# Second attention of a two-layer transformer kernel: another order of stack copies, mask products behind the score products, own rows summed in the projection's banks

**Profile.** How to read it: one execution, slowest core, us unless ns; L and a number is a source line. 1 busy time by engine, 2 the same in 40 slices (tenths; PEclk the granted TensorE clock), 3 DMA queues, 4 the chain that set the end, 5 groups by cost and what they waited for, 6 DMA issues and landing times.

```text
span 256.6 us, 4445 instructions; the slowest of 8 cores (249.3 to 256.6 us)
## 1 busy us (share of the span) xinstructions
PE 233.3 (91%) x1568; PEld 169.4 (66%) x1568; DVE 177.6 (69%) x410; ACT 135.7 (53%) x392; POOL 116.5 (45%) x120
## 2 busy tenths in 40 slices
PE   7979997999999999999999899999959999977591
PEld 2648674676666666566676699988746767655391
DVE  1392799858977898989949577697663356812944
ACT  2351657265646464646451946665533567652493
POOL 0000136563976868686950013011999996020200
PEclk9995999999999999999999999999997999979998
DMA  7999806604040000070000000000000000000001
GB/s 171 222 277 376 304 20 230 266 0 163 3 165 0 3 3 0 0 284 4 0 4 0 1 3 0 3 0 0 3 0 3 0 1 3 0 4 0 0 3 41
DMA packets 5318, 16.39 MB, mean 64 GB/s; under 512 B 816, under 2 KB 1712, under 8 KB 4656
## 3 DMA queue, kind: packets, MB, share of 16 engines
q1 hardware_dynamic: 4720, 12.95, 15.9%
q0 software_dynamic: 432, 3.15, 3.4%
q10 hardware_dynamic: 144, 0.01, 0.1%
HBM read 15.84 MB, written 0.26 MB: 63 GB/s over the span
## 4 chain that ended last, share of the span: by engine, by line
PE 71%; ACT 7%; issue 7%; DVE 5%; DMA 4%; SPq 2%; POOL 2%; POOLq 1%; DVEq 0%; ACTq 0%
PE banks L667 13%; PE banks L814 8%; PE banks L700 7%; PE banks L682 7%; DMA late<-in_wqT 4%; PE banks L829 4%; ACT arena_r L1062 3%; PE banks L628 3%; PE banks L719 3%; PE banks L981 3%; PE banks L870 2%; PE banks L642 2%; PE banks L711 2%; PE banks L644 2%; PE banks L646 2%
## 5 line engine op out<-in xcount | busy, mean ns | idle before, releaser
L509 POOL TENSOR_TENSOR arena<-arena 128x128 f32<-128x128 f32 (+1 forms) x64 | 47.7, 758 | 46.5 <-DVE arena L1444 45.8
L1062 ACT ACTIVATE arena<-banks 128x512 f32<-128x512 f32 (+3 forms) x69 | 30.0, 459 | 63.8 <-PE banks L682 36.9
L667 PE MATMUL banks<-arena 128*128 128x128 f32 (+3 forms) x128 | 44.2, 442 | 0.3 <-ACT arena L1062 0.3
L1138 ACT ACTIVATE arena<-banks,arena 128x128 f32<-128x128 f32 (+1 forms) x64 | 33.7, 533 | 8.5 <-DVE arena L1427 8.5
L1427 DVE TENSOR_REDUCE arena<-banks 128x1 f32<-128x128 f32 (+1 forms) x64 | 29.5, 482 | 11.1 <-PE banks L668 10.7
L541 POOL TENSOR_TENSOR late<-late,arena 128x2048 f32<-128x2048 f32 x6 | 25.5, 4248 | 9.1 <-DVE x_tok L1356 8.8
L682 PE MATMUL banks<-consts,arena 128*128 128x128 f32 x160 | 26.3, 280 | 1.9 <-POOL arena L509 1.1
L682 PEld LDWEIGHTS banks<-consts,arena 128*128 128x128 f32 x160 | 16.8, 141 | 14.1 <-issue 7.4
L814 PE MATMUL banks<-arena_r 128*128 128x256 f32 x160 | 22.4, 285 | 1.3 <-POOL arena_r L574 1.3
L814 PEld LDWEIGHTS banks<-arena_r 128*128 128x128 f32 x160 | 20.4, 191 | 2.0 <-POOL arena_r L574 1.8
L667 PEld LDWEIGHTS banks<-arena 128*128 128x128 f32 x128 | 19.9, 191 | 1.9 <-issue 1.0
(11 more groups left out here) (164 smaller groups left out, 479.7 us busy)
## 6 DMA issues: line engine op xcount, KB each, us to landing
late<-in_owT SPq DMA_DIRECT2D x4, 512.0 KB, 14.5
late<-in_wqT SPq DMA_DIRECT2D x4, 384.0 KB, 11.2
arena<-in_wkvT SPq DMA_DIRECT2D x2, 512.0 KB, 10.3
arena_r<-in_gate_codes POOLq DMA_DIRECT2D x1, 1024.0 KB, 7.0
arena_r<-in_up_codes POOLq DMA_DIRECT2D x1, 1024.0 KB, 8.7
arena_r<-in_down_codes POOLq DMA_DIRECT2D x1, 1024.0 KB, 10.6
late<-in_fp_up SPq DMA_DIRECT2D x1, 1024.0 KB, 4.9
late<-in_fp_down SPq DMA_DIRECT2D x1, 1024.0 KB, 4.9
```

Source lines behind the costliest of these rows:

```text
L509: pool.tensor_tensor(probs_q, probs_q, weight[:, hh, q:q + 1].broadcast_to([P, PROBS[q]]), ALU.mult)\
L667: pe.matmul(to[:, o:o + wide], qT[:, hh, q * P:(q + 1) * P], kT[:, hh, 0:wide], start=True, stop=False)
L1062: copy = lambda to, src, scale=1.0: act.activation(to, src, ACT.Copy, scale=scale)
L1138: act.activation(probs_of(hh, q), scores_bank[i][:, QOFF[q]:QOFF[q] + wide], ACT.Exp, bias=nmax[:, hh, q:q + 1], scale=1.0, accum_out=psum ...
```

**Old kernel.**

| what | us |
|---|---|
| runs of the kernel before | 259.88 and 282.3 (median 271.09) |
| profiled execution, its own time | 258.38 |
| its span, slowest core (all cores 249.3 to 256.6) | 256.6 |
| TensorE busy | 233.3 (91%) |
| VectorE busy | 177.6 (69%) |
| ScalarE busy | 135.7 (53%) |
| GpSimd busy | 116.5 (45%) |

**Computes.**

```python
x = _layernorm(x + _L0_attn_ref(x, ...))       # latent attention with 16 heads, rope, causal
x = _layernorm(x + _L0_ffn_ref(x, ...))        # silu(x Wg) * (x Wu), times Wd, integer weights with scales
x = _layernorm(x + _L1_attn_ref(x, w_qkv, w_out))
x = _layernorm(x + _L1_ffn_ref(x, ...))        # weights rounded to MXFP4, gelu between

def _L1_attn_ref(x, w_qkv, w_out):             # HEADS = 16, HEAD_DIM = 16
    b, s, _ = x.shape
    qkv = (x @ w_qkv).reshape(b, s, 3, HEADS, HEAD_DIM)
    q, k, v = (qkv[:, :, 0], qkv[:, :, 1], qkv[:, :, 2])
    q = q / jnp.sqrt(jnp.float32(HEAD_DIM))
    scores = jnp.einsum('bqhd,bkhd->bhqk', q, k)
    causal_mask = jnp.arange(s)[:, None] >= jnp.arange(s)[None, :]
    scores = jnp.where(causal_mask[None, None], scores, NEG)
    attn = jax.nn.softmax(scores, axis=-1)
    out = jnp.einsum('bhqk,bkhd->bqhd', attn, v).reshape(b, s, HIDDEN)
    return out @ w_out
```

**Modification.**

- The 16 copies into the stacks are dealt out anew: ScalarE makes 11, VectorE 5 (before 8 and 8), and the products wait for the counts that this order gives. `queries_out(1)` stands ahead of `spread_queries(0)`, and the copy of the own columns of the first half goes from VectorE to ScalarE.
- In `late`, `early` and `columns` the mask products (bf16 identity times mask) follow all score products of the pair; `early` has one mask product of 512 columns in place of two of 256. The first signal of `columns` so comes behind all four score products.
- `maxima_kept` writes the two heads of pair n into query stacks 2n and 2n+1 (before: both into stack n).
- `inverses1` and `contexts1` stand one pair later, behind `maxima_kept` of the odd pair; `values_kept` stands behind `maxima_kept`.
- `own_rows` leaves pair 1 and its bank 7, and is summed in the projection's banks ahead of the projection; its copy by ScalarE and the residual sums by VectorE are gone, and the statistics and the normalisation read PSUM.
- The 8 parts of `fp4_back`: the first four at pairs 2 to 5 (before 4 to 7), the last four at pair 7 (before between and behind the statistics and normalisation of the tail).

```diff
--- before.py
+++ after.py
@@ -79,7 +79,11 @@
 AMAX_PARTS = 4
 BACK_PARTS = 4
 OFFSET_PARTS = 4
-BACK_AT = {4: (0,), 5: (1,), 6: (2,), 7: (3,)}
+BACK_AT = {2: (0,), 3: (1,), 4: (2,), 5: (3,), 7: (4, 5, 6, 7)}
+
+
+STACKS_A, STACKS_D = (5, 7, 10, 11), 5
+KEYS_COPIED, QUERIES_COPIED = (5, 6, 9, 11), 8
 NB = 2048 // BS
 ROUND = 1.5 * 2.0 ** 22
 FP4_MAX = 6.0
@@ -232,9 +236,7 @@
         self.xs_T = sem(stage + "_xs_T")
         self.xT_ready = sem(stage + "_xT_ready")
         self.own_T = sem(stage + "_own_T")
-        self.own_out = sem(stage + "_own_out")
         self.ownT_d = sem(stage + "_ownT_d")
-        self.own_kept = sem(stage + "_own_kept")
         self.q_out = sem(stage + "_q_out")
         self.k_out = sem(stage + "_k_out")
         self.v_out = sem(stage + "_v_out")
@@ -914,10 +916,10 @@
             pe.wait_ge(z.xT_ready, 2)
             keys_out(1)
             pe.wait_ge(z.q_second, 1)
+            queries_out(1)
             pe.wait_ge(z.stacks_a, 2)
             pe.wait_ge(z.stacks_d, 2)
             spread_queries(0)
-            queries_out(1)
             pe.wait_ge(z.k_second, 2)
             spread_keys(1)
             pe.wait_ge(z.stacks_a, 4)
@@ -925,22 +927,21 @@
             spread_queries(1)
 
             def own_rows():
-                pe.wait_ge(z.v_ready, 2)
+
                 for t in range(TOT):
                     for c in range(2):
-                        last = pe.matmul(bank[7][:, t * D:(t + 1) * D], selpad[:, c, :], x_tok[:, 2 * t + c, :],
-                                         start=(c == 0), stop=(c == 1))
-                last.then_inc(z.own_out, 1)
+                        pe.matmul(bank[t][:, 0:D], selpad[:, c, :], x_tok[:, 2 * t + c, :], start=(c == 0), stop=False)
 
             def late(n):
 
                 if n < HG:
-                    pe.wait_ge(z.stacks_a, 4 + n + 1)
-                    pe.wait_ge(z.stacks_d, 4 + n + 1)
+                    pe.wait_ge(z.stacks_a, STACKS_A[n])
+                    pe.wait_ge(z.stacks_d, STACKS_D)
                 if n:
                     pe.wait_ge(z.maxed, 2 * n - 1)
                 for e in range(2):
                     pe.matmul(late_rows[:, e], q_stack[:, 2 * n + e, P:2 * P], k_stack[:, n, :], start=True, stop=False)
+                for e in range(2):
                     last = pe.matmul(late_rows[:, e, 2 * P:4 * P], ident_bf, ownrow_bf, start=False, stop=True)
                 last.then_inc(z.rows_out, 1)
 
@@ -948,11 +949,11 @@
                 if n:
                     pe.wait_ge(z.maxed, 2 * n)
                 else:
-                    pe.wait_ge(z.stacks_a, 6)
+                    pe.wait_ge(z.stacks_a, KEYS_COPIED[1])
                 for e in range(2):
-                    pe.matmul(early_rows[:, e], q_stack[:, 2 * n + e, 0:P], k_stack[:, n, 0:2 * P], start=True, stop=False)
-                    last = pe.matmul(early_rows[:, e], ident_bf, ownrow_bf, start=False, stop=True)
-                last.then_inc(z.rows_out, 1)
+                    pe.matmul(early_rows[:, e], q_stack[:, 2 * n + e, 0:P], k_stack[:, n, 0:2 * P], start=(e == 0), stop=False)
+                pe.matmul(early_rows, ident_bf, ownrow_bf.unsqueeze(1).broadcast_to([P, 2, 2 * P]), start=False, stop=True)\
+                    .then_inc(z.rows_out, 1)
 
             def maxima_T(n):
 
@@ -960,7 +961,7 @@
                 if n:
                     pe.wait_ge(z.max_kept, 2 * n)
                 else:
-                    pe.wait_ge(z.stacks_a, 7)
+                    pe.wait_ge(z.stacks_a, KEYS_COPIED[2])
                     pe.wait_ge(g.cleared, 6)
                 for t in range(TOT):
                     last = pe.transpose(max_bank[:, t * P:(t + 1) * P], max_cols[:, n % 2, t, :], ident)
@@ -972,16 +973,18 @@
                 if n:
                     pe.wait_ge(z.exped, 2 * n - 1)
                 else:
-                    pe.wait_ge(z.stacks_a, 8)
-                    pe.wait_ge(z.stacks_d, 7)
-                diagonals = owncol_bf.unsqueeze(1).broadcast_to([P, 2, OWN])
-                for j, to in enumerate((front, back[:, 0], back[:, 1, :, 0:SPAN[2]], back[:, 1, :, SPAN[2]:SPAN[1]])):
+                    pe.wait_ge(z.stacks_a, KEYS_COPIED[3])
+                blocks = front, back[:, 0], back[:, 1, :, 0:SPAN[2]], back[:, 1, :, SPAN[2]:SPAN[1]]
+                for j, to in enumerate(blocks):
                     if j == 1 and n:
                         pe.wait_ge(z.exped, 2 * n)
-                    pe.matmul(to, k_stack[:, n, j * P:(j + 1) * P], q_stack[:, 2 * n:2 * n + 2, j * OWN:TO], start=True, stop=False)
-                    last = pe.matmul(to[:, :, 0:OWN], ident_bf, diagonals, start=False, stop=True)
-                    if j in (0, TT - 1):
-                        last.then_inc(z.columns_out, 1)
+                    pe.matmul(to, k_stack[:, n, j * P:(j + 1) * P], q_stack[:, 2 * n:2 * n + 2, j * OWN:TO],
+                              start=(j < TT - 1), stop=False)
+                diagonals = owncol_bf.unsqueeze(1).broadcast_to([P, 2, OWN])
+                pe.matmul(blocks[0][:, :, 0:OWN], ident_bf, diagonals, start=False, stop=True).then_inc(z.columns_out, 1)
+                for j, to in enumerate(blocks[1:], 1):
+                    last = pe.matmul(to[:, :, 0:OWN], ident_bf, diagonals, start=False, stop=(j != TT - 2))
+                last.then_inc(z.columns_out, 1)
 
             def weighted(i):
 
@@ -989,7 +992,7 @@
                 if i:
                     pe.wait_ge(z.ctx_ready, i)
                 else:
-                    pe.wait_ge(z.own_kept, 1)
+                    pe.wait_ge(z.v_ready, 2)
                 for j in range(TT):
                     for r in range(HG):
                         h = HG * i + r
@@ -1008,7 +1011,7 @@
                 if n + 1 < HN:
                     late(n + 1)
                 if n == 0:
-                    pe.wait_ge(z.stacks_d, 8)
+                    pe.wait_ge(z.stacks_a, QUERIES_COPIED)
                     values_out(0)
                 maxima_T(n)
                 if n + 1 < HN:
@@ -1019,8 +1022,6 @@
                     pe.wait_ge(z.v_ready, 1)
                     values_out(1)
                 columns(n)
-                if n == 1:
-                    own_rows()
                 if n >= 2 and n % 2 == 0:
                     sums_out(n // 2 - 1)
 
@@ -1029,12 +1030,13 @@
                 for t in range(TOT):
                     for i in groups:
                         last = pe.matmul(bank[t][:, 0:D], ctx1n[:, i, t * P:(t + 1) * P], wo1[:, i, :],
-                                         start=(i == 0), stop=(i == NG - 1))
+                                         start=False, stop=(i == NG - 1))
                     if i == NG - 1:
                         last.then_inc(z.proj_out, 1)
 
 
             pe.wait_ge(z.maxed, 2 * HN - 1)
+            own_rows()
             projected(range(NG - 2))
             weighted(NG - 1)
             projected((NG - 2,))
@@ -1044,7 +1046,6 @@
 
 
 
-            pe.wait_ge(m2.res_done, TOT)
             for t in range(TOT):
 
                 pe.wait_ge(m2.ln_done, t + 1)
@@ -1248,8 +1249,14 @@
                 copy(q_stack.rearrange("p (c r e) t -> p c r e t", c=KD, e=2)[:, :, r, :, half * P:(half + 1) * P],
                      q_spread_bank[r].rearrange("p (c e t) -> p c e t", c=KD, e=2)).then_inc(z.stacks_a, 1)
 
+            def own_kept(half):
+                act.wait_ge(z.own_T, half + 1)
+                copy(xoT[:, :, half * P:(half + 1) * P],
+                     own_bank.rearrange("p (k t) -> p k t", k=KD)[:, :, half * P:(half + 1) * P]).then_inc(z.ownT_d, 1)
+
             act.wait_ge(g.consts_rest, 16)
             inputs_kept(0)
+            own_kept(0)
             inverse_deviation(f1, 1, TT, 1)
             high_keys(0)
             high_queries(0)
@@ -1258,19 +1265,22 @@
             keys_stacked(0, 0)
             keys_stacked(0, 1)
             high_keys(1)
+            high_queries(1)
+            queries_stacked(0, 0)
             queries_stacked(0, 2)
-            queries_stacked(0, 3)
-            high_queries(1)
             keys_stacked(1, 0)
             keys_stacked(1, 1)
+            queries_stacked(1, 1)
+            queries_stacked(1, 3)
             keys_stacked(1, 2)
+            queries_stacked(1, 2)
             keys_stacked(1, 3)
 
             def maxima_kept(n):
                 act.wait_ge(z.max_T, n + 1)
                 for e in range(2):
                     of = slice(STACK * e + MAX_ROW, STACK * e + MAX_ROW + 2)
-                    copy(q_stack[of, n, :], max_bank[of, :]).then_inc(z.max_kept, 1)
+                    copy(q_stack[of, 2 * n + e, :], max_bank[of, :]).then_inc(z.max_kept, 1)
 
             def exps1(n):
                 at = 2 * n % HALVES
@@ -1295,19 +1305,14 @@
                 act.activation(inverse1, log_sums, ACT.Exp, scale=-1.0).then_inc(z.inverted, 1)
 
             for n in range(HN):
-                if n == 0:
-                    values_kept(0)
```

(50 more changed lines are left out.)

**Outcome.** Faster: a run takes 3.9% less time than it did.

The changed kernel takes 250.93 us (median of 11 runs, 247.25 to 253.75) against 258.9 us of the kernel before (median of 10 runs). The ratio is 0.961, 95% interval 0.956 to 0.967: faster by 3.9%. The medians take in slower executions, in which some cores were granted a lower clock; the ratio leaves them out. The profiled execution of the changed kernel took 251.87 us. Its cores 0 and 3 ran 4 to 5 us longer than most of the others: their granted clock was 0.50 of full speed from 20 to 25 us, far ahead of the second attention.

The account below looks back on a forecast made before the run. TensorE was taken as the spine, losing time in waits for other engines' copies and at lower clock. 2.5 + 1.8 + 1.0 + 3.0 = 8.3 us off 258.4 and 259.9 gave about 251; forecast 251.5, range 247.5 to 257.5 us.

Parts of the forecast that it names:

- Start of the stage: Start of the second attention: value products no longer wait for stack copies, plus some lower clock and the values' copy; 2.5 us.
- The first term: Start of the second attention: the value products' wait for VectorE's two late stack copies goes, as ScalarE takes them; 1.3 us.
- The second term: Same start: part of the lower clock, and the values' copy no longer ahead of the first maxima's; 1.2 us.
- Inverses out of the way of the column products: Every second pair: two ScalarE instructions go behind the column products; 0.8 us three times, 2.4 us, of which 1.8 taken.
- Masks behind the products: Pairs of heads: mask products no longer alternate types with score products in 24 groups; about 1 us in all, an estimate.
- The later signal to ScalarE: Pairs, part of the slower case: front exponentials signalled one microsecond later stretch each pair by that.
- Own rows: 1.78 us leave pair 1 and return ahead of the projection, where TensorE would partly have waited; at most 0.5 us, taken as 0.
- Tail: After the projection: residual sums and two FP4 transposes leave the path, GpSimd's last cast no longer delays the feed-forward; about 3.0 us.
- The other way round, 262 us: Low clock for own rows and projection, late FP4 parts delaying contexts, and later exponentials eat the 8.3 us; 262 us.

**Why the prediction was right, and where its terms were off.**

The prediction was 251.5 us, 8.3 us off. The measured time is 250.93 us, and the stretch that the change touches, from the first score product of the second attention (the first row product) to the end of the kernel, is 8.66 us shorter (69.20 to 60.54 us, median core of a profiled execution). The whole time cannot check the sum more finely than that, as the eleven runs spread over 6.5 us.

The main cause is that TensorE lost products' time and waiting time in about equal parts: it was busy 4.3 us less (55.2 to 50.9 us) and idle 4.2 us less (13.9 to 9.6 us). The products' time is the mask products' order (about 2.0 us), the lower clock that no longer falls on the first projection (1.66 us), and small rests. The waits are those in the tail, for VectorE's normalisation and for GpSimd's last FP4 cast (2.65 us), those at the start of the stage (1.0 us), and those for ScalarE in the pairs of heads (0.6 us). No one part carries it: with the inverses put back alone the stretch was 2.3 us longer, with the last four FP4 transposes 2.2 us, with the mask products between the score products 1.5 us, with the stack copies dealt as before 1.3 us, and with the own rows in pair 1, along with the residual sums, 0.5 us.

- **Start of the stage, forecast 2.5 us, measured 1.47 us: mis-sized.** The first term, 1.3 us for VectorE's two late stack copies, came about in the main: with the copies dealt as before the stretch from the first row product to the first column product (the first one of `columns`) went from 8.62 back to 9.74 us. The prediction had read the wait on one core; before, it was 1.27 us in four cores and 0.55 us in the other four. The second term, 1.2 us from a part of the lower clock and from the values' copy, failed: 0.35 us of the measured gain is left for it. The low clock stayed: before, the granted clock of this stretch was 0.51 to 0.53 in four cores, 0.81 or 0.82 in three and 1.00 in one; after, it was 0.52 to 0.62 in all eight. Where the clock stayed at full speed the gain was larger: 8.06 us on the one such core before, 6.1 us on two cores of the kernel with only the FP4 parts put back.
- **Inverses out of the way of the column products, forecast 1.8 us (2.4 before a discount), measured 2.32 us when put back alone.** In the kernel with the masks and own rows as before too, they account for only 1.0 us (the pairs' 4.18 us less 1.35 us for the masks and 1.83 us for the own rows, each measured alone). So what the same 0.8 us of ScalarE cost hangs on how long TensorE's own products are. Some discount was due, but not for the reason given: the exponentials and contexts that come later in return show no cost in the traces.
- **Masks behind the products, forecast 1 us, measured 1.35 us in the pairs and 0.21 us in the last one.** The prediction named no row for this term. The pair's four column products and four masks took 1.14 us alternating and 0.93 us in order. The later signal to ScalarE, feared in the prediction as one microsecond for each pair, is 0.35 us later in a pair read on core 7 (the first exponential starts 0.96 us behind the first column product, with the old order 0.61 us); its cost was not measured by itself and did not undo the gain.
- **These two overlap.** Masks, inverses and own rows put back together cost 4.18 us in the pairs, not the 5.50 us of their single costs. While TensorE waits for ScalarE, shorter products only lengthen the wait: ahead of the last pair's column products it was idle 2.10 us with the inverses put back alone, 1.72 us with the masks and own rows put back too. With the masks alone put back it was 1.0 us, in the changed kernel 1.38 us. For masks and inverses the forecasts add up to 2.8 us, and together they gave 2.35 us in the pairs and 0.21 us behind them.
- **Own rows, forecast 0, measured 0.1 us, for another reason than given.** The prediction had them fall partly into a wait of TensorE ahead of the projection. There is none: TensorE was not idle between the last pair's column products and the last weighted group, before or after. With the own rows back in pair 1 the pairs were 1.83 us longer and the piece behind the last pair 1.73 us shorter, so they cost their full length in either place.
- **The clock in the first projection, 1.66 us, stood in no term: this is the step that the prediction missed.** It counted a gain from the clock only at the start, where none came. Before, in 7 of 8 cores, the first projection ran at the lower clock right behind the last pair: eight products took 3.61 us on core 7 and 1.95 us on the core without, and the piece from the last pair's first column product to the last weighted group 4.68 against 3.02 us. After, no core of eight has it. The own rows' 1.73 us stand in that piece now, so its length hides the gain: -1.66 us from the clock, -0.21 us from the masks and +1.73 us of own rows make the -0.15 us that was measured, to 0.01 us.
- **Tail, forecast 3.0 us, measured 2.89 us.** The prediction's rows add up to 3.5 us (0.43 us twice, 0.68 us twice, 1.3 us), and it took 3.0 without saying why. The FP4 transposes and the cast on GpSimd behind them are worth 2.24 us and the residual sums 0.46 us, in place of 2.7 and 0.9, each by a kernel with that part alone put back; the 0.2 us left over was in neither of the two.
- **The other way round, 262 us, did not come.** Own rows and projection ran at full clock, and the four late FP4 transposes (2.48 us) ended well before the last contexts.

So the total was close by luck in part. The start gave 1.0 us less than forecast, masks, inverses and own rows together 2.7 us against 2.8, the tail 0.1 us less, and the clock in the first projection gave 1.66 us that nobody had counted; without it the stretch would have gained 7.0 us. What stays open is what decides whether the low clock falls in the first projection. In one profiled execution of each kernel it was there in 7 of 8 cores before, in 4 of 8 with masks, inverses and own rows put back, in 1 of 8 with only the inverses, and in none of the others. The wait ahead of it doesn't settle it: 1.72 us was followed by the low clock on one core and not on another of the same execution, and 2.10 us, in the kernel with only the inverses put back, was followed by it in one core of eight.

**What to carry to other kernels.**

Short instructions that sit between the signal an engine waits for and the copy that answers it (here 0.8 us of ScalarE for denominators that nobody needed yet) can cost nearly their full length each time round (2.32 of 2.43 us for three times, with the inverses put back alone), and less where the waiting engine's own products are longer (1.0 us with the masks and own rows as before too); move them behind that copy. Where a stage has two reasons to wait, put parts back together as well as singly: the masks' and the inverses' gains overlapped by 1.3 us. Compare busy times on the same core or by the median of all: the slowest cores' pages showed TensorE 2.8 us less busy, the median core was 4.8 us less busy. And read a stage by stretches between fixed instructions, in all cores: they repeat to some hundredths of a microsecond in one kernel whose whole times spread by 6.5 us.

**What the runs showed of the hardware.**

- The granted clock can fall behind a short wait in a busy stage: before, TensorE waited 1.72 us for ScalarE ahead of the last pair and ran products behind it at half clock in 7 of 8 cores (granted clock 0.63 to 0.68 over that piece). That the wait is the cause is not shown, as a core with the same wait kept its full clock. Taking out waits doesn't always bring the clock back: at the start of the stage every core idled less after the change than before, and none was granted more than 0.62, where four had 0.81 to 1.00 before.
- VectorE's sum of two 128x512 tiles took 1.93 or 1.94 us with GpSimd's cast beside it, on all cores of the kernel before and of the kernel with the FP4 parts put back, and 0.68 us without, on all cores of the changed kernel. The Trainium skill, page "GPSIMD Engine Reference", section "8. Key points", says that GpSimd shares its SBUF interfaces with VectorE and contends with VectorE instructions that have two SBUF inputs; these rows agree.
- Alternating fp32r score products with bf16 mask products cost 0.21 us for each group of eight column and mask products, with the same shapes in both orders. Whether it is the change of type that costs, or that each mask product then adds into the bank that the product just ahead of it wrote, was not separated.
